# Three SBUF transposes of a retention layer as DMA transposes, in place of TensorE transposes and ScalarE copies

### Which function is being tuned?

```python
xn = _layernorm(x, axis=-1)
# retention, for each head
q = xn @ wq;  k = xn @ wk * 128 ** -0.5;  v = xn @ wv;  g = xn @ wg
qr = q * cos + _rotate_every_two(q) * sin
kr = k * cos + _rotate_every_two(k) * sin
qk = jnp.einsum('bhik,bhjk->bhij', qr, kr) * mask      # causal, decaying
qk = qk / clip(abs(qk.sum(-1)), 1.0, None)
out = jnp.einsum('bhij,bhjd->bhid', qk, v)
out = out * rsqrt(mean(out * out, -1) + 1e-5)
s = (silu(g) * out) @ wo
# int8 product
q_lhs = clip(round(xn / lhs_scale), -127, 127);  q_rhs = ...   # int8
g2 = silu((q_lhs @ q_rhs) * lhs_scale * rhs_scale)
x = x + s * g2
```

### What was edited?

Three transposes change their engine. Each normalized tile (128 x 1,024), each 128 x 128 block of rotated keys, and each 128 x 256 quarter of a gated output becomes one `dma_start_transpose` of the SyncE queue from SBUF to SBUF. The eight TensorE transposes through the PSUM buffer `psT` and the ScalarE copy out of it go away. The gated output's transposes were collected and emitted at the end of the next group; the DMA is emitted right after the VectorE operation that writes its quarter. The transposes of the int8 branch stay on TensorE.

```diff
@@ normalized tiles, in the first stage
-            for j in range(8):
-                p.op(T, (lambda j=j, stg=stg: lambda t: t.transpose(
-                    ps_t[:, 128 * j:128 * j + 128],
-                    stg[:, 128 * j:128 * j + 128], idb[:, :]))(),
-                    reads=[bstg, b_tabs], writes=[b_psT])
-            dst = xn.rearrange("p (c t) -> p c t", c=NC)[
-                :, :, 128 * i:128 * i + 128]
-            src = ps_t[:, 0:1024].rearrange("p (j c) -> p j c", j=8)
-            p.op(SC, (lambda dst=dst, src=src: lambda s: s.copy(dst, src))(),
-                 reads=[b_psT], writes=[b_xng[tg]])
+            p.dma(SY, xn.rearrange("p (c t) -> p c t", c=NC)[
+                :, :, 128 * i:128 * i + 128], stg[:, 0:1024],
+                reads=[bstg], writes=[b_xng[tg]], tr=True)
@@ rotated keys, once a head
-        for b8 in range(2):
-            for k8 in range(8):
-                i = 8 * b8 + k8
-                p.op(T, (lambda i=i, k8=k8: lambda t: t.transpose(
-                    ps_t[:, 128 * k8:128 * k8 + 128],
-                    kd[:, 128 * i:128 * i + 128],
-                    idb[:, :]))(),
-                    reads=[b_kd4[i // 4], b_tabs], writes=[b_psT])
-            p.op(SC, (lambda b8=b8: lambda s: s.copy(
-                ktm[:, 1024 * b8:1024 * b8 + 1024],
-                ps_t[:, 0:1024]))(),
-                reads=[b_psT], writes=[b_ktm])
+        for i in range(NT):
+            p.dma(SY, ktm.rearrange("p (i f) -> p i f", i=16)[:, i:i + 1, :],
+                  kd[:, 128 * i:128 * i + 128],
+                  reads=[b_kd4[i // 4]], writes=[b_ktm], tr=True)
@@ gated output, four times in each of four groups of a head
-                        for hf in range(2):
-                            tslot = 2 * ii + hf
-                            def mk_tp(hf=hf, tslot=tslot, ii=ii):
-                                def go():
-                                    p.op(T, (lambda: lambda t: t.transpose(
-                                        ps_t[:, 128 * tslot:128 * tslot + 128],
-                                        zsb[:, 256 * ii + 128 * hf:
-                                             256 * ii + 128 * hf + 128],
-                                        idb[:, :]))(),
-                                        reads=zsw + [b_tabs], writes=[b_psT])
-                                return go
-                            tp_pending.append(mk_tp())
-                        if ii == 3:
-                            def mk_ev():
-                                c0 = (2 * h) % 8
-                                dst = zdst.rearrange(
-                                    "p (c b t) -> p c b t", c=8, b=16)[
-                                    :, c0:c0 + 2, 4 * gI:4 * gI + 4, :]
-                                src = ps_t[:, 0:1024].rearrange(
-                                    "p (b c t) -> p c b t", b=4, c=2)
-                                def go():
-                                    p.op(SC, (lambda: lambda s: s.copy(
-                                        dst, src))(),
-                                        reads=[b_psT],
-                                        writes=[b_z[2 * h], b_z[2 * h + 1]])
-                                return go
-                            tp_pending.append(mk_ev())
+                        c0 = (2 * h) % 8
+                        dst = zdst.rearrange("p (c t) -> p c t", c=8)[
+                            :, c0:c0 + 2, 128 * It:128 * It + 128]
+                        p.dma(SY, dst, zsb[:, 256 * ii:256 * ii + 256],
+                              reads=zsw, writes=[b_z[2 * h]], tr=True)
```

### Where does the old version spend its time?

One profiled execution on the slowest core, in us unless ns is written; L12 is line 12 of the kernel. 1 busy time (PEld: TensorE's weight loads), 2 busy tenths in 40 slices (PEclk: granted clock), 3 DMA queues, 4 the chain that ended last, 5 costly groups with the idle time before them and its releaser, 6 DMA issues.

```text
span 1374.1 us, 15552 instructions; the slowest of 8 cores (1360.4 to 1374.1 us)
## 1 busy us (share of the span) xinstructions
PE 809.2 (59%) x4768; PEld 475.9 (35%) x4768; DVE 723.8 (53%) x1541; ACT 364.9 (27%) x598; POOL 88.8 (6%) x105
## 2 busy tenths in 40 slices
PE   0111387586586457535743584458445845499997
PEld 0000362372372244224522451236223522244443
DVE  1777413504535586567656755676667655322221
ACT  0222232332332323123322231223122323132221
POOL 1000000000000000000000000000000001022222
PEclk9999996698599579567966796569767975599999
DMA  6622001401421600330133012401240114323232
GB/s 120 114 62 61 16 1 15 63 1 17 61 63 23 131 28 20 46 61 16 32 42 66 16 31 31 76 16 32 35 73 16 31 16 61 47 81 104 92 108 92
DMA packets 52658, 69.33 MB, mean 50 GB/s; under 512 B 19424, under 2 KB 35936, under 8 KB 52576
## 3 DMA queue, kind: packets, MB, share of 16 engines
q0 software_dynamic: 38608, 26.32, 14.3%
q1 hardware_dynamic: 13968, 42.01, 9.7%
HBM read 86.25 MB, written 8.39 MB: 69 GB/s over the span
## 4 chain that ended last, share of the span: by engine, by line
PE 43%; DVE 32%; issue 11%; ACT 10%; DMA 2%; DVEq 1%; ACTq 0%; POOL 0%; SPq 0%; POOLq 0%
PE psG L1077 8%; DVE arena L561 7%; PE psX L766 5%; DVE arena L557 4%; PE psX L739 4%; PE psB L766 4%; PE psB L739 3%; DVE arena L935 3%; PE psX L713 2%; ACT arena L774 2%; PE psA L1098 2%; DVE arena L869 2%; PE psB L713 2%; PE psG L887 2%; PE psB L1098 2%
## 5 line engine op out<-in xcount | busy, mean ns | idle before, releaser
L887 PE MATMUL psG<-arena 128*128 128x257 bf16 x320 | 84.5, 389 | 177.9 <-ACT arena L874 171.6
L561 DVE TENSOR_TENSOR arena<-arena 128x1024 f16<-128x1024 f16 x192 | 132.9, 692 | 20.4 <-DVE arena L557 0.5
L784 DVE TENSOR_TENSOR arena<-arena 128x512 bf16<-128x512 bf16 x64 | 27.1, 424 | 182.5 <-ACT arena L774 182.5
L1077 PE MATMUL psG<-arena 128*128 128x512 bf16 x512 | 113.1, 379 | 0.0
L887 PEld LDWEIGHTS psG<-arena 128*128 128x128 bf16 x320 | 31.8, 118 | 232.1 <-issue 225.3
L478 PE MATMUL psT<-arena 128*128 128x128 bf16 x128 | 16.2, 305 | 146.5 <-DVE arena L472 131.1
L557 DVE TENSOR_SCALAR arena<-arena 128x1024 f16<-128x1024 f16 x192 | 82.1, 428 | 21.1 <-DVE arena L561 0.9
L766 PE MATMUL psX<-arena 128*128 128x512 bf16 x256 | 75.9, 450 | 27.3 <-DVE arena L787 27.3
L777 PE MATMUL psX<-arena 128*128 128x512 bf16 x64 | 26.6, 415 | 101.5 <-ACT arena L774 54.2
L713 PE MATMUL psX<-arena 128*128 128x256 bf16 x512 | 77.1, 315 | 0.0
L1121 DVE TENSOR_TENSOR arena<-psG,arena 128x512 f32<-128x512 f32 x32 | 20.6, 686 | 96.8 <-PE psG L1077 96.8
(11 more groups left out here) (124 smaller groups left out, 1403.3 us busy)
## 6 DMA issues: line engine op xcount, KB each, us to landing
arena<-x_tm SPq DMA_DIRECT2D x48, 512.0 KB, 3.8
arena<-rhsT SPq DMA_DIRECT2D x16, 512.0 KB, 3.7
out<-arena SPq DMA_DIRECT2D x32, 256.0 KB, 2.2
arena<-wv POOLq DMA_DIRECT2D x8, 512.0 KB, 7.9
arena<-wg POOLq DMA_DIRECT2D x8, 512.0 KB, 6.3
arena<-aba POOLq DMA_DIRECT2D x8, 512.0 KB, 7.9
arena<-abb POOLq DMA_DIRECT2D x8, 512.0 KB, 5.2
arena<-wo POOLq DMA_DIRECT2D x16, 256.0 KB, 3.8
```

The costliest lines, as they stand in the source:

```text
L561: p.op(V, (lambda bsrc=bsrc, th=th: lambda v: v.tensor_add(bwh[:, 0:1024], bsrc[:, 0:1024], th[:, 0:1024]))(), reads=bx + ([buf_] if first ...
L887: gI=gI, rJ=rJ: lambda t: t.matmul(ps_g[:, 512 * ii:512 * ii + 257], scsb[:, sso + 128 * ii:sso + 128 * ii + 128], vr[:, VRS * Jt:VRS * Jt ...
L1077: ins = t.matmul(ps_g[:, go + 512 * hf:go + 512 * hf + 512], ztens[:, zc:zc + 128], wo_b[:, 1024 * c + 512 * hf:1024 * c + 512 * hf + 512] ...
```

### How fast was the old version?

| | |
|---|---|
| time, median of 2 runs | 1381.39 us (1380.17 to 1382.61) |
| profiled execution, its own time | 1375.96 us |
| its span on the slowest core | 1374.1 us (all cores: 1360.4 to 1374.1) |
| mean granted TensorE clock | 0.808 on that core |
| busy: TensorE, weight loads beside it | 809.2 us (59%), 475.9 us |
| busy: VectorE | 723.8 us (53%) |
| busy: ScalarE | 364.9 us (27%) |
| busy: GpSimd | 88.8 us (6%) |
| chain that ended last | TensorE 43%, VectorE 32%, issue 11%, ScalarE 10%, DMA 2% |

### What was predicted before the run?

The prediction took a chain of short hand-overs between TensorE, VectorE and ScalarE to bound the kernel ahead of its last stage. Its sum, 1381 - 80 + 265 to 485, gave 1566 to 1786 us; it expected 1670 us, range 1530 to 1880 us.

### Faster or slower?

The kernel now needs 39.9% more time.

The changed kernel takes 1932.38 us (median of 11 runs) against 1381.0 us (median of 10): a ratio of 1.3989, with a 95% interval of 1.3946 to 1.4031. It is slower by 551 us. That lies outside the stated range, whose upper end was 1880 us.

What follows compares the result with a forecast made beforehand.

Steps and rivals of the forecast that it cites:

- The two mechanisms: Inside heads: VectorE waiting on each preceding quarter's transfer, 145 to 215 us; sixteen key transfers in series, 120 to 240 us.
- a saving of 80 us: Transposes and copies leave the chain of waits: 24 x 1 + 8 x 3, some 2 us for each of 16 activation blocks.
- A transfer takes 2 to 3 us: Estimate for one transposing transfer, 2.0 to 3.0 us, beside shortest comparable landings of 2.2 us (store) and 3.8 us (load).
- The quarters' waits: Gated outputs' scalings share one buffer name: three waits of 2 to 3 us in each of 24 blocks, 145 to 215 us.
- The keys' chain: Sixteen key transfers a head, one name, 32 to 48 us, a folding load behind: 15 to 30 us a head, 120 to 240.
- All else: Outside quarters and keys: 80 us saved on the chain of waits, against 0 to 30 us more in the activation stage.
- The activation stage: Activation blocks trade about 2.2 us each for a transfer's landing: 0 to 30 us more.

### Why the direction was right and the size wrong

The forecast was 1670 us (1530 to 1880) and the time is 1932 us. The two mechanisms on which the forecast rested were there; each cost somewhat more than its range's middle. What failed is the step that gave all other parts of the kernel a saving of 80 us: they lost 114 us. What follows takes the steps in turn.

**Main cause.** The transposing transfers are slow in latency, and the program put that latency in series. Giving each of a head's sixteen key blocks a name of its own, so that a transfer no longer waited for the one before and each state product waited for its own block alone, brought 1932 to 1712 us. Giving each quarter of a gated output a name too, so that VectorE no longer waited for a landing before it wrote the next quarter, brought 1712 to about 1495 us. The transfers, their bytes and their queue were the same in all three. So 220 + 217 = 437 us of the 551 us come from the waits that shared names force, together with what stood behind them.

**A transfer takes 2 to 3 us: right.** The median from issue to landing was 2.3 us. A key block of 32 KB took 2.22 us when no weight loads ran beside it, a quarter of 64 KB 2.28 us, a normalized tile of 256 KB 3.1 us. The Trainium skill ("DMA: Bandwidth & Descriptors", Anatomy of one DMA — SWDGE (gpsimd) path) puts the fixed cost of a DMA on the GpSimd path at about 2 us, most of it the receipt of the last write. These transfers go through SyncE's queue, and their smallest total, 2.22 us, is near that; the trace can't show where within it the time goes.

**The quarters' waits, 145 to 215 us: right in mechanism, slightly above the range.** The forecast let VectorE wait three times in a block of four quarters, 6 to 9 us in each of 24 blocks. It measured 217 us by names, and 235 us with the gated outputs back on TensorE. VectorE waited 96 times, three in each of 32 blocks, 2.6 us each. The eight blocks at the starts of heads were left out of the sum. How much of their waits was hidden behind TensorE was not measured apart.

**The keys' chain, 120 to 240 us with a load behind it: right in mechanism, near its upper end.** It measured 220 us by names and 249 us with the keys back on TensorE. The term that was mis-sized is the length of the sixteen: 32 to 48 us were assumed and 52 us measured, so the state product waited 35 us a head where the forecast had it 12 to 28 us late. With no weight loads beside them the sixteen needed 36 us, which the assumption held. The other 16 us are contention: right after the products for the keys, the GpSimd queue loads the next head's weights, and five transfers beside them took 4.4 to 6.8 us. When those loads waited for the keys, the sixteen shrank to 36 us; but the kernel gained 44 us and not the 112 us of seven heads at 16 us. In part this is because the loads then ran beside the quarters' transfers, whose waits rose from 251.5 to 287.2 us; TensorE's busy time also rose by 34 us, at a lower clock, and how much of that counted is open.

**All else, a gain of 80 us against a loss of 0 to 30: wrong, and most of the miss.** The middle of the forecast's sum is 1676 us, 256 us under the measured time. The quarters are 37 of these 256 us and the keys 40; the other 179 us lie here. With both kinds of waits gone, the forecast would have the kernel at 1301 to 1331 us. It took about 1495 us: all else was 114 us slower, where the middle of the sum had it 65 us faster. The engine work that the change removes did come back where nothing else stood in the way: in the two heads in which VectorE does no rounding for the int8 branch, this kernel was 13.8 and 3.9 us faster than the one before. In the five heads in which it does ("folding"), the kernel was 120 us slower, and the forecast had no term for that beyond the keys.

What it lacked is the queue. It had put one load a head behind the keys; in truth every load of the int8 branch that follows a group stands behind that group's transposes as well. SyncE spent a median of 1.17 us to issue one transposing DMA, where a plain load of 512 KB took it 0.38 to 0.43 us, and it takes them in order, after the waits of each. In a folding head of the kernel with both kinds of names, issuing and waiting for these loads were 33 us of the chain, and VectorE's waits for them came to 166.2 us in all, against 12.3 us before. Moving those loads to ScalarE's queue, with shared names, took 54 us off the changed kernel, though the keys' waits stayed. That shows that the queue costs time in the changed kernel. That it is the whole of the 120 us was not tested: the kernel with both kinds of names was not run with the loads moved, and its TensorE clock, 0.747 against 0.808 before, is a rival for a part.

**The activation stage, 0 to 30 us more: wrong in sign as the sum used it.** The stage grew by 21 us, which is part of the 114 us above. The forecast's 80 us of savings already held some 2 us for each of the 16 tiles, 32 us, and its 0 to 30 us is what a landing costs beyond a saving of 2.2 us a tile: the same saving was counted twice, and the sum had the stage 2 to 32 us shorter. Four tiles follow one another at 3.1 to 3.2 us each, where the eight TensorE transposes of a tile and their copy took 2.3 us. The load of the next group, 3.8 to 6.2 us, is issued behind them in the same queue: VectorE's waits for these loads rose from 25.9 to 50.6 us.

**Not foreseen: the clock.** The mean granted TensorE clock fell from 0.808 to 0.675; in a folding head it was 0.63 where it had been 0.73. 512 transposes were gone, which had been 60 us of TensorE's busy time, yet that fell only from 809.2 to 799.2 us. The query and key products, for one, were busy for 146.5 us before and 163.2 us after (512 of them). Both levels stand in one head of the changed kernel: eight of these products took 1.74 us at a granted clock of 1.00, the full 2.4 GHz, and eight others 3.43 us at 0.50, which is 1.2 GHz. In the longer stretches TensorE stood idle for more of the time: it was busy for 79 of 140 us in a folding head before and 79 of 214 us after. What part of these us lay on the chain is open; no run here separates it from the waits.

**Rate against latency.** The rival reading, that the transfers cost by number or bytes, falls with the two kernels that only gave names: they kept every transfer and shed 437 us. Taking away half of the bytes (gated outputs, 235 us) and a quarter of them (keys, 249 us) was also worth about the same. The Trainium skill ("Advanced Engine Details and Errata", X-Bar Transpose (TRN2)) has transpose DMAs on TRN2 as fast as regular ones. Here a transposed tile of 256 KB took 3.1 us and a plain store of 256 KB 2.1 us, so in latency the measurement does not bear that out, and on the sustained rate it says nothing, as no run here loads the engines enough.

### What carries over to other kernels?

When short engine work is replaced by DMAs, count how many landings come one behind another, through shared buffer names, staging that is written piece by piece, and the queue's own order; each cost 2.2 to 3.1 us here, from 32 KB to 256 KB. Then ask which loads stand behind the new transfers in the same queue, and which bulk loads run beside them. If such a change is wanted, name every piece apart first: the same 272 transfers cost 551 us with shared names and about 114 us without. Another queue for the loads brought 54 us with shared names, and was not tried with names apart. No kernel here with DMA transposes was faster than the one before.

### What did the runs show of the hardware?

- Transposing transfers from SBUF to SBUF overlap well: the sixteen of a head were issued in 21.3 us when none waited for another, and took 36 to 52 us one by one.
- Issuing one occupied SyncE for 1.17 us (median), a plain load of 512 KB for 0.33 us before the change and 0.38 to 0.43 us after it.
- Beside weight loads of the GpSimd queue a 32 KB transfer took up to 6.8 us in place of 2.22 us, with the 16 DMA engines busy for 44% of the 53 us of those sixteen transfers.
